# Core beside the next step's inverse, with the projections set between the core's groups

**Trace summary.** The page is one execution under the profiler, slowest core; times in us unless marked ns, Lnnn a source line. Parts: engine busy times, 40 slices in busy tenths (PEclk is TensorE's granted clock), DMA queues, the critical chain, the costliest instruction groups (busy, mean ns, idle before and its releaser), DMA issues. The chain is left out here.

```text
span 1063.9 us, 31221 instructions
## 1 busy us (share of the span) xinstructions
PE 834.1 (78%) x13520; PEld 634.8 (60%) x13520; DVE 665.1 (63%) x1267; ACT 367.5 (35%) x683; POOL 117.5 (11%) x182
## 2 busy tenths in 40 slices
PE   6586697895899799889889879186882899999910
PEld 5565576773568577567567756154452787887800
DVE  2698598796679878878877967933138122222226
ACT  2533435523534542553452552122220122222215
POOL 2000000000000000000000000000001445445244
PEclk9887698998999999999999999599796899999965
DMA  8110002007001100300200100100105799999768
GB/s 270 72 43 2 4 1 83 4 1 245 24 4 41 63 4 1 102 4 2 81 23 2 62 23 3 47 36 2 60 29 228 270 363 362 356 345 372 237 145 239
DMA packets 48626, 113.16 MB, mean 106 GB/s; under 512 B 8576, under 2 KB 8704, under 8 KB 48368
## 3 DMA queue, kind: packets, MB, share of 16 engines
q1 hardware_dynamic: 42224, 96.50, 25.0%
q0 software_dynamic: 6272, 14.68, 6.4%
HBM read 84.34 MB, written 26.84 MB: 104 GB/s over the span
## 5 line engine op out<-in xcount | busy, mean ns | idle before, releaser
L463 PE MATMUL bank<-xnT,wring 128*128 128x256 f32 x768 | 168.6, 381 | 0.0
L463 PEld LDWEIGHTS bank<-xnT,wring 128*128 128x128 f32 x768 | 145.8, 191 | 23.7 <-issue 3.3
L1592 PEld LDWEIGHTS ps_g<-xgT,wring 128*128 128x128 f32 x1024 | 120.8, 194 | 17.2 <-issue 17.2
L1592 PE MATMUL ps_g<-xgT,wring 128*128 128x128 f32 x1024 | 121.3, 277 | 1.3 <-ACT xgT L1622 1.3
L996 DVE SCALAR_TENSOR_TENSOR cv<-pre,taps,cv 128x1024 f32<-128x1024 f32 x72 | 92.3, 1282 | 22.6 <-ACTq L754 21.2
L1725 DVE TENSOR_TENSOR hid<-ps_g,sg 128x160 f32<-128x160 f32 x32 | 10.4, 324 | 148.3 <-ACT sg L1632 148.3
L1501 POOL MEMSET xgT<- 128x512 f32 x2 | 1.0, 532 | 785.7 <-POOLq L1803 785.7
L596 PE MATMUL bank<-hT,sg_w 128*128 128x256 f32 x256 | 69.0, 407 | 1.7 <-issue 1.7
L1622 ACT ACTIVATE xgT<-ps_x 128x320 f32<-128x320 f32 x32 | 14.0, 437 | 160.6 <-PE ps_x L1581 160.6
L606 PE MATMUL bank<-sd_w,sh_h 128*128 128x512 f32 x128 | 64.0, 630 | 0.9 <-DVEq L1117 0.9
L596 PE MATMUL bank<-hT,su_w 128*128 128x256 f32 x256 | 63.2, 390 | 1.8 <-issue 1.8
(11 more groups left out here) (189 smaller groups left out, 1401.7 us busy)
## 6 DMA issues: line engine op xcount, KB each, us to landing
wring<-in_ffn_W_gate SPq DMA_DIRECT2D x32, 512.0 KB, 8.6
wring<-in_ffn_W_up SPq DMA_DIRECT2D x32, 512.0 KB, 10.1
wring<-in_ffn_W_down SPq DMA_DIRECT2D x32, 512.0 KB, 11.6
x_in<-in_attn_x SPq DMA_DIRECT2D x8, 512.0 KB, 3.8
x_res<-in_attn_x SPq DMA_DIRECT2D x8, 512.0 KB, 4.5
x_rows<-x SPq DMA_DIRECT2D x8, 512.0 KB, 2.9
h_rows<-h SPq DMA_DIRECT2D x8, 512.0 KB, 3.8
side_rows<-acc_sb SPq DMA_DIRECT2D x8, 512.0 KB, 5.2
```

The costliest lines, as they stand in the source:

```text
L463: m = te.matmul(bank[:, c * COLS:(c + 1) * COLS], wqkv[:, w, kt, ct * P:(ct + 1) * P], xnT[:, kt, :], start=(kt == 0), stop=(kt == KT - 1))
L1592: m = te.matmul(ps_g[q % 2][:, (2 * a + i) * P:(2 * a + i + 1) * P], w[:, k, i * P:(i + 1) * P], xgT[q % 2][:, k, :], start=(k == 0), stop ...
```

**Timings so far.**

| what | before |
|---|---|
| median of 3 runs | 1058.81 us (1057.84 to 1060.47) |
| the profiled execution's own time | 1065.67 us |
| its span | 1063.9 us |
| TensorE busy in the span | 834.1 us (78%) |
| VectorE busy in the span | 665.1 us (63%) |
| ScalarE busy in the span | 367.5 us (35%) |
| granted TensorE clock, mean | 0.912 |

**Task.**

```python
# x: 2 x 1024 x 512, 16 heads of 32, all float32
x = x + layernorm(attn(layernorm(x)))
x = x + layernorm(moe(layernorm(x)))

def attn(x):
    q, k, v = (silu(causal_conv4(x @ W)) for W in (Wq, Wk, Wv))
    beta = sigmoid(x @ Wb)
    q, k = l2norm(q), l2norm(k)              # per head
    # chunked delta rule, the state S goes from chunk to chunk
    M = tril(k_beta @ k.T, -1) + I
    u, w = solve(M, v_beta), solve(M, k_beta)
    for each chunk:
        u = u - w @ S
        o = q @ S + tril(q @ k.T) @ u
        S = S + k.T @ u
    return rmsnorm(o) * onorm_w @ Wo

def moe(x):                                  # 32 experts, 4 per token
    routed = the four picked experts' silu(x @ Wg) * (x @ Wu) @ Wd, weighted
    shared = silu(x @ Sg) * (x @ Su) @ Sd
    return routed + shared
```

**Change tried.** The core of step `s - 1` and the inverse of step `s` share one pass of VectorE. Keys and queries, values and the masked query products are held twice, so that a step's can be made while the core reads those of the step before. The projections of step `s + 1` are cut into 12 pieces and set between the core's groups; `FILL` names what TensorE does after each of the core's 16 blocks (B the beta product, X the turned input, G the grams, P projections, W output projection, H the turned rows, R the router, E and F the shared layer's first products, V and Y its last, O the output's mean squares). The output projection, the router and the shared layer come a pass later, behind the last core two more fills hold what is left, and the hardware loop is written out as single passes on all engines. In the diff the last two new `body` functions are ScalarE's and VectorE's.

```diff
-SIZE = dict(X=2, P=6, H=2, V=1, Y=1, E=2, F=1, I=1, O=2, G=4, W=2)
-LAG = dict(P=0, G=0, X=-1, O=1, W=1, H=2, E=2, F=2, I=2, V=3, Y=3)
-ORDER = dict(begin="XPGX", one="PXOGW", two="PHEXFOGIW", loop="PHVYEXFOGIW", seven="PHVYEFOGIW", end="HVYEFIOWVYHEFIVY")
...
+PIECES = dict(X=1, H=1, O=1, G=4, P=12, W=8, E=8, F=8, V=4, Y=4)
+BANKS = dict(X=2, H=2, O=2, G=4, P=6, W=2, E=2, F=2, V=1, Y=1)
+FILL = ["BXRWW", "WWW", "WWW", "PP", "GPP", "GFF", "GFF", "GFF", "FFPP", "HPP", "PP", "VVVV", "YYYY", "PP", "", "EEEEOEEEE"]
+FILLS = {0: ["BGGGGXPPPPPPPPPPPP"], STEPS + 1: ["RWWWWWWWWFFFFFFFFVVVVYYYYH"], STEPS + 2: ["REEEEEEEEFFFFFFFFVVVVYYYY"]}
+def step_of(body, section):
+    if section in "XP":
+        return body + 1
+    if section in "BG":
+        return body
+    if section == "O":
+        return body - 1
+    if section in "WH" or (section == "E" and body < STEPS + 2):
+        return body - 2
+    return body - 3
...
-    kq = sb("kq", [P, G, 2, CH])
+    kqs = [sb(f"kq{n}", [P, G, 2, CH]) for n in range(2)]
...
-    v_tok = sb("v_tok", [P, G, DK])
+    v_toks = [sb(f"v_tok{n}", [P, G, DK]) for n in range(2)]
...
-    grams = sb("grams", [P, G, 2, CH])
+    grams = sb("grams", [P, 3, G, CH])
...
+        def project(s, n, c):
+            w, half = (1, 0, 2)[n // 2], n % 2
+            if c == 0:
+                pe.wait_ge(xnT_ready, 2 * (s + 1))
+                ring.wait_free(pe, "P", s, n)
+            bank = ring.bank("P", s, n)
+            ct = 2 * half + c
+            for kt in range(KT):
+                m = te.matmul(bank[:, c * COLS:(c + 1) * COLS], wqkv[:, w, kt, ct * P:(ct + 1) * P], xnT[:, kt, :],
+                              start=(kt == 0), stop=(kt == KT - 1))
+            if c == 1:
+                m.then_inc(ring.full("P", s, n), 1)
...
-        FILL = ["VVVVR", "Y", "", "Y", "YY", "E", "", "E", "EE", "D", "", "D", "DD", "F", "", "F"]
...
-        def body(s, phase):
-            project(s, phase)
-            if phase != "one":
-                turn_h(s - 2, phase)
-            core(s - 1, phase, filler(s, phase), s + 1, 0 if phase == "one" else s - 1)
-            if phase != "seven":
-                turn_x(s + 1, phase)
-            if phase != "one":
-                for q in (2, 3):
-                    shared_up(s - 2, phase, "F", 0, q)
-            gram(s, phase, (0, 1))
-            output_squares(s - 1, phase)
-            gram(s, phase, (2, 3))
-            if phase != "one":
-                for q in range(4):
-                    shared_up(s - 2, phase, "F", 1, q)
-            out_proj(s - 1, phase)
...
+        turn_x(0)
+        for n in range(BANKS["P"]):
+            for c in range(2):
+                project(0, n, c)
+        for body in range(STEPS + 3):
+            if 0 <= body - 1 < STEPS:
+                core(body - 1, fill_for(body))
+            else:
+                fill_for(body)(0)
...
+        def body(s):
+            core, last, old = s - 1, s - 2, s - 3
+            new = s < STEPS
+            nxt = s + 1 < STEPS
+            if new:
+                take_beta(s)
+            if nxt:
+                take_x(s + 1)
+            if old >= 0:
+                take_scores(old)
+            take_new(core, 0)
+            if new:
+                silu_factor(s, 1)
+                silu_factor(s, 0)
+            take_output(core, 0)
+            if last >= 0:
+                rstd(1, last)
+                scale_y(last)
+            if nxt:
+                take_projection(s + 1, 0)
+            take_new(core, 1)
+            if nxt:
+                take_projection(s + 1, 1)
+            if new:
+                silu_factor(s, 2)
+            if last >= 0:
+                rstd(2, last)
+            take_output(core, 1)
+            if last >= 0:
+                scale_h(last)
+            if old >= 0:
+                gate_factor(old, 1)
+            if new:
+                key_norms(s)
+            take_new(core, 2)
+            if nxt:
+                take_projection(s + 1, 2)
+            if last >= 0:
+                take_h(last)
+            if nxt:
+                take_projection(s + 1, 3)
+                take_projection(s + 1, 4)
+            take_output(core, 2)
+            square_q(core)
+            if s + 2 < STEPS:
+                rstd(0, s + 2)
+            if old >= 0:
+                take_shared(old, 0)
+            take_new(core, 3)
+            if old >= 0:
+                take_shared(old, 1)
+            if nxt:
+                take_projection(s + 1, 5)
+            take_output(core, 3)
             square_output()
+            if last >= 0:
+                gate_factor(last, 0)
+            output_norm(core)
             end_steps()
...
+        def body(s):
+            core, last, old = s - 1, s - 2, s - 3
+            new = s < STEPS
+            residual(core, 0)
+            if old >= 0:
+                hidden_gate(old, 0)
+            if new:
+                conv(0, 1, s)
+                conv(1, 0, s)
+            next_state(core, 0)
+            if new:
+                silu_kq(0, 1, s)
+            if old >= 0:
+                hidden_up(old, 0)
+            if new:
+                silu_kq(1, 0, s)
+            if last >= 0:
+                rows_moments(last)
+            if new:
+                conv_begin(2, s)
+            if last >= 0:
+                mean_shift(1, last)
+            residual(core, 1)
+            if new:
+                conv_end(2, s)
+            if last >= 0:
+                rows_residual(last)
+            if new:
+                masks(s, 0)
+            if last >= 0:
+                mean_shift(2, last)
+            next_state(core, 1)
+            if new:
+                masks(s, 1)
+            if old >= 0:
+                route_scores(old)
+            if new:
+                masks(s, 2)
+                silu_v(s)
+                turn_v(s)
+                masks(s, 3)
+                problems()
+            residual(core, 2)
+            if old >= 0:
+                hidden_gate(old, 1)
+            if new:
+                row_weights(s)
+            if old >= 0:
+                hidden_up(old, 1)
+                route_groups(old)
+            if new:
+                inverse_diagonal(range(1, 8))
+            next_state(core, 2)
+            if new:
+                scale_v(s)
+                inverse_diagonal(range(8, HB - 1))
+                column_weights()
+                turn_first()
+            if s + 2 < STEPS:
+                first_moments(s + 2)
+            residual(core, 3)
+            if new:
+                below_times_first(0)
+            if old >= 0:
+                route_experts(old)
+            next_state(core, 3)
+            if new:
+                turn_k(s)
+            output_sums(core)
+            if new:
+                below_times_first(1)
+            if s + 2 < STEPS:
+                first_scale(s + 2)
+            if new:
+                second_times(0)
+            scale_output(core)
+            if new:
+                second_times(1)
+                inverse_by_token()
             end_steps()
```

More of the change, by code:

```diff
@@ new lines, in pieces_of, with all_jobs @@
+def pieces_of(body):
+    done = dict.fromkeys("BRXHOGPWEFVY", 0)
+    slots = []
+    for letters in FILLS.get(body, FILL):
+        slot = []
+        for c in letters:
+            if 0 <= step_of(body, c) < STEPS and not (body == STEPS + 1 and c == "E"):
+                slot.append((c, step_of(body, c), done[c]))
+                done[c] += 1
+        slots.append(slot)
+    return slots
+def all_jobs():
+    order = [("X", 0, n) for n in range(BANKS["X"])] + [("P", 0, n) for n in range(BANKS["P"])]
+    for body in range(STEPS + 3):
+        for slot in pieces_of(body):
+            for c, step, n in slot:
+                if c in "BR":
+                    continue
+                if PIECES[c] == 1:
+                    order += [(c, step, b) for b in range(BANKS[c])]
+                elif n % (PIECES[c] // BANKS[c]) == 0:
+                    order.append((c, step, n // (PIECES[c] // BANKS[c])))
+    return {job: n for n, job in enumerate(order)}
@@ L84 @@
+JOBS = all_jobs()
 class Ring:
@@ L89, in __init__, with bank, wait_free, wait_full @@
         self.banks, self.filled, self.freed = banks, filled, freed
[L91 to L126, removed]
+    def bank(self, *job):
+        return self.banks[JOBS[job] % RING]
+    def wait_free(self, pe, *job):
+        if JOBS[job] >= RING:
+            pe.wait_ge(self.freed[JOBS[job] % RING], JOBS[job] // RING)
+    def wait_full(self, eng, *job):
+        eng.wait_ge(self.filled[JOBS[job] % RING], JOBS[job] // RING + 1)
+    def full(self, *job):
+        return self.filled[JOBS[job] % RING]
+    def free(self, *job):
+        return self.freed[JOBS[job] % RING]
 def step_part(nc, ctx, dram, shared):
@@ L331, in move_beta @@
             sp.wait_ge(beta_ready, s + 1)
-            if not (isinstance(s, int) and s == 0):
-                sp.sem_inc(sp_passed, 1)
```

(242 more changed lines are left out.)

307 lines of the change are left out of this document (65 added, 242 removed).

**Outcome.** Change in run time: -3.3%.

| what | before | after |
|---|---|---|
| median | 1059.64 us (4 runs) | 1024.84 us (4 runs, 1022.96 to 1026.64) |
| ratio, 95% interval | | 0.9669 (0.9639 to 0.9698) |
| the profiled execution's own time, span | 1065.67 us, 1063.9 us | 1025.37 us, 1023.6 us |
| VectorE, TensorE busy | 665.1, 834.1 us | 664.2, 833.7 us |

The kernel became 34.8 us faster and its busy times stayed: time went out of waits and gaps. The profiled execution of before lies about 6 us above its median, so the two traces differ by more, 40.3 us, than the medians.

The account below looks back on a forecast made before the run. The prediction took VectorE's round trip with the core as the bound, TensorE in full steps after the change. Stretches lose 13 twice, 6, and 2 four times, 40 us; the tail adds 10, net about 29: 1031 us, between 1010 and 1052.

Parts of the forecast that it names:

- The reason given: In VectorE's pass, the next step's inverse fills waits for the core's matmuls, up to 1.38 us at a group.
- the one on TensorE's gaps: In full steps TensorE's 78.01 us busy plus gaps awaiting no engine remain; about 2 us each is won.
- The early passes: The stretches at 92.50 and 178.60 us, before routing, shared and output work begin, lose about 13 us each.
- The pass without projections: The stretch at 609.50 us, which has no projection, loses about 6 us.
- The tail: The stretch from 695.50 us grows by about 10 us, as more later work stands behind the last core.
- The sum: Over the whole kernel, 40 us off and about 10 us on, net about 29 us, forecast 1031 us.
- The feared slowdown by finer interleaving: TensorE's gaps grow 2 us in each of seven steps, ending near 1080 us; chance of slower 0.13.

**Why the prediction was right in its number and wrong in its reason.**

The forecast was 1031 us, the kernel took 1024.84 us, a ratio of 0.9669 (0.9639 to 0.9698). The reason given, that VectorE's waits in the core get filled by the next step's inverse, is not the cause, so the number was met by luck: an overlap that paid nothing in sum stood in the forecast for two gains that it did not contain.

- **The main cause** is that 30 bare counter increments in each full pass of TensorE's stream, which no one waits for, were dropped, with two of the transfer queue's. The old kernel with its loops written out and without the increments, in the old order of work, took 1031.74 us, a ratio of 0.9707; with the loops written out but the increments kept it took 1057.82 us, a ratio of 0.996. The four full passes, those with all kinds of work in them, were 80.9 to 81.7 us long without them and 84.3 to 88.0 us with them.
- **The second part** is a stall of 11.93 us, in one pass, behind the zero-filling of a table. The old kernel with only that moved earlier took 1053.4 us, a ratio of 0.9898. With both edits it took 1021.08 us, a ratio of 0.9602, so the two are enough for all of the gain.
- **The reordering itself** brought nothing in sum: the changed kernel is not faster than the old order with these two edits. Against that kernel its seven passes are 16.3 us shorter together, 4.6 us of it in the first pass (only 1.4 us against the 74.89 us of the old order without the increments alone) and 8.6 us in the last two, and it pays 5.3 us until the first solve and 14 us in the tail. VectorE's waits for other engines, which the reordering was to fill, were 7.5 to 8.7 us in the undisturbed full passes of before, 3.1 to 3.9 us in the old order with both edits and are 2.0 to 4.4 us in the new one: they fell without it. Nor were most of VectorE's idle times waits for the core's matmuls, as the forecast had it: of 14.3 us idle in the pass of before from 351.15 us these were 4.2 us.
- **The step that failed** is the one on TensorE's gaps: the forecast took the gaps that wait for no other engine, most of them inside the core's matmuls, for a floor that the reordering could only meet, and so gave full passes 2 us each. They were no floor: 5.5 to 6.5 us in a full pass before, 2.1 to 4.2 us in the old order without the increments, 0.4 to 2.3 us in the new order. Full passes lost 5.3 to 8.8 us each. What the new order wins in these gaps it pays in three of the four full passes by a new wait of 3.7 us for VectorE to free a bank.
- **The early passes** were judged by windows cut at equal lengths, which made each look 86 us long whatever work it held. From one pass's first solve (its first matmul with the inverse) to the next pass's they were 79.26 and 94.71 us. The 13 us forecast for each came out as 5.8 and 14.5 us, most of the second being the stall, which the forecast did not see. In the old order, dropping the increments alone took 4.4 us off the first one.
- **The pass without projections** was given 6 us and lost 10.9 us. The old order with both edits needs 80.93 us there and the new one 76.28 us, so in this pass the overlap did win 4.7 us.
- **The tail** came out near its forecast: 10 us longer by forecast, 11.6 us measured. The start, for which the forecast had no term, became 5.4 us longer.
- **The sum** has a slip of about 1 us: 40 us off and 10 us on are 30, not 29, and the forecast's base of 1058.81 us less 30 is 1028.81, not 1031. It changes nothing above.
- **The feared slowdown by finer interleaving** did not come, but the new order is brittle: with the inverse put back behind the core the kernel took 1100.9 us, with the projections put back as one block 1123.28 us, both slower than before the change.

Two things stay open. The changed kernel was not run with the increments put back: its order leaves fewer gaps than the old order without them, so with its long matmuls between the short ones it may hide a part of their price by itself, and how its own gain splits is not shown. And it is not shown why an increment of its own costs TensorE so much. With the increments and the loops written out, most gaps inside the core stand 126 or 127 matmuls apart, and not at the increments themselves; without the increments they stand 127, 128 or 255 apart and are smaller in sum. So the increments go with the length of the gaps, and their distance is there without them. The Trainium skill ("Runtime: NRT & Kernel Launch", Instruction fetch mechanics) says that the sequencer fetches blocks of 256 instructions ahead and that crossing one is mostly hidden. By that section of the Trainium skill an estimate for the distance is 127 or 128 matmuls with as many weight loads, which fits the gaps; no run here shows the fetching itself, and the hiding is nearly complete in a full pass after the change (0.62 us), partial in the old order without the increments (2.1 to 4.2 us) and poor with them (7.22 us). The same section of the Trainium skill gives taken branches as a reason to write loops out; here that was worth 0.4% in the old order.

**What to carry to other kernels.**

When a rewrite also drops bookkeeping, put the bookkeeping's removal on the old order first: here it gave most of the gain there, and the reordering added none on top. Gaps in an engine's stream that wait for no other engine are not a floor; look at what stands in its instruction stream besides the work. Cut windows at an event of the kernel, never at equal lengths, before reading a period from them.

**What the runs showed of the hardware that was not expected.**

- Counter increments as instructions of their own are not free for TensorE: with 30 of them in a pass (and two of the transfer queue's) the four full passes took 85.9 us on average, without them 81.2 us, in the same order of work and with loops written out in both. About 3 of these 4.7 us are gaps that wait for no engine, 6.2 us against 3.3 us a pass. The Trainium skill ("PSUM — Partial Sum Buffer", Engine vs sequencer instructions) tells semaphore operations apart as run by the sequencer alone; no run here shows that, as the profile counts no such instruction as busy.
- Eight transfers of 512 KB and one of 160 KB from the same buffer held up its next writer by 11.93 us, and through two in-order engines the core by 11.77 us.
